# The small DMAs of the attention maxima move from SyncE to ScalarE

### What is the reference?

```python
x = _L0(x, ctx)                  # XA: layernorm(x + attn(x, ctx) @ Wo + bo), x (64, 256, 256), ctx (64, 120, 256)
def _L1(src, tgt, ...):          # src = ctx, tgt = x
    x = src + _mha(ln(src), ln(src), ..., enc_bias)          # ENC
    memory = x + relu(ln(x) @ ff1.T + b1) @ ff2.T + b2       # feed-forward A
    y = tgt + _mha(yn, yn, ..., causal_bias)                 # SA
    y = y + _mha(ln(y), memory, ..., cross_bias)             # CA
    return y + relu(ln(y) @ ff1.T + b1) @ ff2.T + b2         # feed-forward B
def _mha(...):
    scores = q @ k / sqrt(16) + bias
    out = softmax(scores) @ v
```

### What does the change do?

The step `mv` leaves SyncE's list. ScalarE, in its step `mt`, signals its copy, waits for that signal, and issues the four DMAs itself; the DMAs, their sizes and places are the same. TensorE's step `st` waits on the same semaphore, counted by ScalarE's step. The loads that SyncE does once at the start were tied in part to `mv`; `ahead_at_least` puts those up to number 6 ahead of the load of XA's output matrix.

```diff
 SP_ORDER = """
-    ldCT/1 ldXT/1 w.o.CA/4 w.q.XA/1 w.v.XA/1 w.o.SA/3 w.k.CA/3 w.q.CA/3 mv.ENC/2 w.v.ENC/2 w.q.SA/2 w.k.SA/2
-    w.o.ENC/2 w.v.CA/3 ldX/1 mv.XA/1 w.o.XA/1 w.v.SA/2 w.q.ENC/1 ldC/1 w.k.ENC/1 mv.CA/3 store/4 w.k.XA/0
-    mv.SA/2
+    ldCT/1 ldXT/1 w.o.CA/4 w.q.XA/1 w.v.XA/1 w.o.SA/3 w.k.CA/3 w.q.CA/3 w.v.ENC/2 w.q.SA/2 w.k.SA/2 w.o.ENC/2
+    w.v.CA/3 ldX/1 w.o.XA/1 w.v.SA/2 w.q.ENC/1 ldC/1 w.k.ENC/1 store/4 w.k.XA/0
 """
...
-        max_landed = {s[1]: signal(f"max_landed_{PRE[s[1]]}", SP_LAG, [s], 64) for s in SP if s[0] == "mv"}
+        max_landed = {a: signal(f"max_landed_{PRE[a]}", ACT_LAG, [("mt", a)], 64) for a in range(4)}
...
+            def ahead_at_least(s):
+                return 6 if s == ("w", "o", XA) else 0
...
-                        while n_loaded_once[0] <= n_matrix[0]:
+                        while n_loaded_once[0] <= max(n_matrix[0], ahead_at_least(s)):
...
-                    if kind == "mv":
-                        a = s[1]
-                        while n_loaded_once[0] <= {ENC: 6, XA: 6, SA: 8, CA: 12}[a]:
-                            ahead_of_matrix(n_loaded_once[0])
-                            n_loaded_once[0] += 1
-                        wait(sp, (act_done, ("mt", a), seq))
-                        settle(sp)
-                        for c in range(KC):
-                            for p in range(2):
-                                sp.dma_start(QT[a][16 * (1 - p):P:32, p, c, :], MT[a][2 * c + p:P:32, :]).then_inc(
-                                    max_landed[a]["sem"][SP_LAG[s]], 16)
-                        continue
...
-                        wait(pe, (max_landed[a], ("mv", a), seq), *(pair_free(x, it) for x in halves))
+                        wait(pe, (max_landed[a], ("mt", a), seq), *(pair_free(x, it) for x in halves))
...
                     elif kind == "mt":
                         nq = queries(a)
-                        i = copy(MT[a][:, 0:nq], b_[:, 0:nq])
+                        copy(MT[a][:, 0:nq], b_[:, 0:nq]).then_inc(act_done["sem"][ACT_LAG[s]], 1)
+                        wait(act, (act_done, s, seq))
+                        for c in range(KC):
+                            for p in range(2):
+                                act.dma_start(QT[a][16 * (1 - p):P:32, p, c, :], MT[a][2 * c + p:P:32, :]).then_inc(
+                                    max_landed[a]["sem"][ACT_LAG[s]], 16)
+                        continue
```

More of the change, by code:

```diff
@@ L376, in build @@
         beta_done = signal("beta_done", POOL_LAG, of(POOL, "affine"))
-        loaded = {s[0]: signal(s[0] + "_landed", SP_LAG, [s], 16) for s in SP if s[0] not in ("w", "mv")}
-        max_landed = {s[1]: signal(f"max_landed_{PRE[s[1]]}", SP_LAG, [s], 64) for s in SP if s[0] == "mv"}
+        loaded = {s[0]: signal(s[0] + "_landed", SP_LAG, [s], 16) for s in SP if s[0] != "w"}
+        max_landed = {a: signal(f"max_landed_{PRE[a]}", ACT_LAG, [("mt", a)], 64) for a in range(4)}
         matrix_in = [signal(f"matrix_landed{slot}_", SP_LAG, [s for s in SP if s[0] == "w" and matrix_slot(*s[1:]) == slot], 16)
```

### What did one profiled run look like?

How to read it: one execution, slowest core, us unless ns; L and a number is a source line. 1 busy time by engine, 2 the same in 40 slices (tenths; PEclk the granted TensorE clock), 3 DMA queues, 4 the chain that set the end, 5 groups by cost and what they waited for, 6 DMA issues and landing times.

```text
span 4603.2 us, 127229 instructions
## 1 busy us (share of the span) xinstructions
PE 4411.6 (96%) x46160; PEld 3265.0 (71%) x46160; DVE 3807.2 (83%) x6517; ACT 2653.5 (58%) x5569; POOL 916.0 (20%) x1295
## 2 busy tenths in 40 slices
PE   5899999999999999999999999999999999999997
PEld 3677777777777777777777777777777777777765
DVE  4788888888888888888888888888888888888884
ACT  2555556556556556656556556555565565565553
POOL 1212212212112112122122122122122121121220
PEclk7999999999999999999999999999999999999998
DMA  5222222222222222222222222222222222222220
GB/s 178 74 79 72 75 79 75 74 76 78 76 72 80 74 74 78 76 72 79 78 71 78 79 72 76 79 75 72 78 76 76 75 79 74 72 79 76 72 68 24
DMA packets 248566, 353.33 MB, mean 77 GB/s; under 512 B 49952, under 2 KB 116288, under 8 KB 247872
## 3 DMA queue, kind: packets, MB, share of 16 engines
q1 hardware_dynamic: 248080, 352.37, 26.2%
q10 hardware_dynamic: 432, 0.23, 0.0%
HBM read 331.97 MB, written 16.89 MB: 76 GB/s over the span
## 4 chain that ended last, share of the span: by engine, by line
PE 76%; DVE 15%; issue 5%; POOL 1%; SPq 1%; ACT 1%; DVEq 0%; DMA 0%; POOLq 0%; ACTq 0%
PE GP L680 16%; PE GP L672 16%; PE SC L742 10%; PE GP L812 10%; PE GP L787 9%; PE GP L800 5%; PE SC L723 4%; PE SC L710 3%; PE GP L665 2%; DVE PR L1021 2%; DVE OB L1041 2%; DVE OB L1046 2%; DVE PR L1028 2%; DVE X L991 1%; DVE st6D L976 1%
## 5 line engine op out<-in xcount | busy, mean ns | idle before, releaser
L855 ACT ACTIVATE PR<-PR 128x1024 f32<-128x1024 f32 (+2 forms) x768 | 796.5, 1063 | 672.2 <-DVE PR L1021 393.6
L680 PE MATMUL GP<-ff_sb,HID 128*128 128x256 f32 (+1 forms) x3072 | 709.4, 384 | 1.4 <-ACT HID L895 0.9
L680 PEld LDWEIGHTS GP<-ff_sb,HID 128*128 128x128 f32 (+1 forms) x3072 | 563.3, 188 | 99.4 <-issue 21.8
L812 PE MATMUL GP<-YTF,ff_sb 128*128 128x256 f32 x2048 | 488.9, 382 | 1.1 <-ACT YTF L838 1.1
L1010 DVE TENSOR_REDUCE NM_sa<-SC 128x4 bf16<-128x1024 f32 (+1 forms) x384 | 448.7, 1208 | 17.6 <-PE SC L723 17.6
L895 ACT ACTIVATE HID<-GP,col_sb 128x256 f32<-128x256 f32 (+1 forms) x1024 | 350.3, 427 | 140.5 <-PE GP L812 140.5
L812 PEld LDWEIGHTS GP<-YTF,ff_sb 128*128 128x128 f32 x2048 | 380.0, 191 | 49.0 <-ACT YTF L838 1.5
L1021 DVE TENSOR_TENSOR PR<-SC,tk_ca 120x1024 f32<-120x1024 f32 x256 | 301.6, 1220 | 93.8 <-PE SC L742 93.8
L1010 DVE TENSOR_REDUCE NM_ca<-SC 128x8 bf16<-128x960 f32 x256 | 284.5, 1153 | 69.2 <-PE SC L723 64.7
L1010 DVE TENSOR_REDUCE NM_xa<-SC 128x8 bf16<-128x960 f32 x256 | 284.4, 1152 | 60.9 <-PE SC L723 59.8
L1041 DVE STREAM_TRANSPOSE OB<-GP 128x512 f32<-128x512 f32 x448 | 315.7, 705 | 17.6 <-PE GP L787 17.5
(11 more groups left out here) (181 smaller groups left out, 8833.9 us busy)
## 6 DMA issues: line engine op xcount, KB each, us to landing
w_ring<-in_wm SPq DMA_DIRECT2D x1024, 256.0 KB, 2.7
XT<-in_x_t SPq DMA_DIRECT2D x64, 256.0 KB, 2.8
X<-in_x SPq DMA_DIRECT2D x64, 256.0 KB, 2.7
out<-YF SPq DMA_DIRECT2D x64, 256.0 KB, 2.2
CT<-in_ctxt_t SPq DMA_DIRECT2D x64, 120.0 KB, 2.1
C<-in_ctxt SPq DMA_DIRECT2D x64, 120.0 KB, 2.1
QT_xa<-MT_xa SPq DMA_DIRECT2D x256, 4.0 KB
QT_enc<-MT_enc SPq DMA_DIRECT2D x256, 1.9 KB
```

Of the source, the lines that this page charges most:

```text
L680: i = mm(b_[0:nt, D * t:D * (t + 1)], src[:, k, nt * t:nt * (t + 1)], w[:, k, :], start=k == 0, stop=k == n_k - 1)
L812: i = mm(b_[:, n * m:n * (m + 1)], ff1_sb[:, e, k, at:at + P], src[:, k, 0:n], start=k == 0, stop=k == KC - 1)
L855: nc.scalar.activation(dst, src, ACT.Exp).then_inc(p_ready["sem"][ACT_LAG[s]], 1)
```

### How long did it take before?

| what | value |
|---|---|
| time, median of 3 | 4606.52 us (4604.42 to 4607.47) |
| the profiled execution | 4605.05 us, span 4603.2 us |
| granted TensorE clock | 0.989 |
| PE busy | 4411.6 us (96%) |
| DVE busy | 3807.2 us (83%) |
| ACT busy | 2653.5 us (58%) |
| POOL busy | 916.0 us (20%) |
| chain that ended last | PE 76%, DVE 15%, issue 5%, ACT 1% |

### Faster or slower?

Run time went up by 7.5%.

| what | before | after |
|---|---|---|
| time, median | 4605.47 us (4604.07 to 4607.47, 4 runs) | 4953.75 us (4938.93 to 4962.41, 4 runs) |
| ratio | 1 | 1.0752 (95% interval 1.0739 to 1.0765) |
| the profiled execution | 4605.05 us, span 4603.2 us | 4938.93 us, span 4937.1 us |
| granted TensorE clock | 0.989 | 0.978 |
| PE busy | 4411.6 us | 4484.3 us |

The account below looks back on a forecast made before the run. TensorE, busy for 96% of the span, was taken to bound the kernel; 4.4 us a pass by 64 passes gives 282 us, less about 15 us at the start, net 267 us: 4872 us, between 4740 and 4945 us.

Parts of the forecast that it names:

- SyncE's relief brings nothing: SyncE drops four issues (2.15 us), but TensorE hardly ever waited for a matrix, so no time comes back there.
- ENC: 0.7 us a pass: Behind the copy for ENC: exponentials come about 1.4 us late, TensorE has some half a microsecond to spare; 0.7 us lost.
- XA: 1.7 us: Behind the copy for XA: a HID activation and YT_sa follow, closely queued, so about 1.7 us a pass reach TensorE.
- CA: nothing: Behind the copy for CA: ScalarE waited 3.35 us before its next activation anyway, so nothing is lost.
- SA: 2.0 us: Behind the copy for SA: TensorE's product follows directly on the delayed exponential, so 2.0 us a pass reach TensorE.
- The start: 15 us back: At the start: TensorE waited 15.3 us for XA's maxima behind SyncE's table loads; about 15 us may come back.
- Overlap with waits that TensorE has already: Time below forecast if TensorE's delays overlap with existing waits, 1.41 us a pass before the transposition of XN_D.
- A dearer issue on ScalarE: Time above forecast if one DMA issue costs ScalarE more than SyncE, where it took about 0.54 us.
- The strongest way to the other side: ScalarE's issues run beside its activations, holding none up; only the gain at the start is left: 4590 us.

### Why was the prediction right in its mechanism and wrong in its size?

The main cause: issuing a DMA holds up the engine that issues it. Four issues take ScalarE 2.1 us. Behind the copy for SA the next activation starts 2.73 us later than before, together with the wait for its own copy (0.14 us) and the turn of ScalarE's loop (0.43 us), which the copy and the activation had hidden. In three of four places of a pass TensorE, which sets the time, wants what that activation makes at once. A pass grew by 5.38 us (69.71 to 75.09), which is 344 us in 64 passes, and the kernel by 348 us, from 4605.47 to 4953.75 us. With the DMAs of CA alone moved, behind whose copy ScalarE waits 3.35 us anyway, the kernel took 4604.99 us against 4604.63 us: the same issues cost nothing there. With those of SA alone moved it took 4812.24 us, 208 us more.

The prediction was 4872 us (4740 to 4945), slower; the direction and the mechanism were right, the size was too small by 82 us. It added up what the delay behind each of the four copies of maxima (for ENC, XA, CA and SA) would cost TensorE in a pass.

- **SyncE's relief brings nothing.** Right: TensorE waited for a weight matrix 0.2 us in all before, and not at all after, so there was nothing to gain.
- **ENC: 0.7 us a pass.** Measured 0.69 us (22.78 to 23.47), but partly by luck: with ENC and XA moved and SA not, the same stretch grew by 1.34 us; 0.51 us of the difference is a wait of TensorE, because there a VectorE multiplication came 0.11 us behind a GpSimd operation and took 1.43 us in place of 0.42.
- **XA: 1.7 us.** Measured 1.34 us (18.22 to 19.55): TensorE waited 1.27 us for YT_sa, which the second activation behind the copy makes. The term was too large, as it took the activations behind the copy for queued closely; the first of them had waited 0.67 us for TensorE before, and that absorbed a part of the delay:

```profile
2323.37 0.84 ACT L895 ACTIVATE HID<-GP,col_sb 128x256 f32<-128x256 f32 x2 [0.67 <-PE GP L812]
```

- **CA: nothing.** Right: 10.57 us before and after, and the kernel with CA alone moved kept its time.
- **SA: 2.0 us. This is the step that failed.** Measured 3.35 us (18.14 to 21.50). Two terms make the difference of 1.35 us, 86 us in 64 passes. First, 0.55 us: the prediction took 2.2 to 2.3 us for the wait and the issues and let 0.2 to 0.3 us of it be absorbed; the activation came 2.73 us late and 2.55 us reached TensorE (the short stretches, 20.69 against 18.14 us). The 2.2 to 2.3 us themselves were right; what was left out is the turn of ScalarE's loop, which falls behind this copy and was hidden before. In the passes written out without a loop the activation starts 0.05 us after the last issue, inside the loop 0.48 us after it. With only the wait added to the kernel before, the activation came 0.57 us later, 0.43 us of it by this same turn, and the kernel took 4628.24 us, 24 us more. Second, 0.80 us on average is a cost that the prediction did not have at all: after TensorE's wait of 2.47 us the granted clock fell in every second pass, to 0.50 (1.2 GHz) for some 3 us, and those passes were 1.61 us longer (22.30 against 20.69). When the wait was filled with five matmuls that nobody needs, the clock stayed up (0.990 for the whole run), and the changed kernel went from 4953.75 to 4883.15 us, 71 us less.
- **The start: 15 us back.** TensorE's waits for the maxima of XA fell from 15.3 to 5.1 us and for those of ENC from 9.8 to 7.9 us, 12 us in all. The term was 3 us too large.
- **Overlap with waits that TensorE has already** was named as what could bring the time down. It gave little: its waits for XN_D, a layer norm's result, went from 93.1 to 84.6 us.
- **A dearer issue on ScalarE** was named as what could bring the time above the range. It is not what did: one issue took 0.51 us there and 0.50 us on SyncE.

In the profiled executions the kernel grew by 334 us, 67 more than the 267 forecast, and the terms account for that: SA's delay 35 us and the clock 51 us too little, XA 23 us too much, the start 3 us. The median grew by 348 us, since the profiled execution was the fastest of its four. Filling the wait took 55 us off the profiled execution and 71 off the median; what the slower executions lose besides, and a filled wait saves them, no trace shows.

The strongest way to the other side, that ScalarE's issues run beside its activations, did not come true: in the trace the activations behind the copies for ENC, XA and SA start 0.12, 0.11 and 0.49 us after the last issue ends. The Trainium skill, "DMA: Bandwidth & Descriptors", section "Issuing engines are not separate DMA queues", says that issuing on several engines at once only saves the sequencer's time, "which is usually small relative to the DMA itself". No row here shows how long these DMAs themselves took. In this case one issue takes 0.51 us for 4 KB, four of them 2.1 us, and where the engine that issues has something to do, that time is most of what the move costs.

That the changed kernel's runs spread over 23 us (4938.93 to 4962.41), and with the wait filled over 3 us (4880.9 to 4884.3), stays open. A low clock in more passes of one run than of another would be a reason, but the granted clocks of the four (0.978, 0.985, 0.982 and 0.983 at 4938.93, 4947.64, 4962.41 and 4959.86 us) do not bear it out: the fastest has the lowest.

### What carries over to other kernels?

Before a DMA moves to a computing engine, take the row of one issue times their number, add the wait for the engine's own result, and look behind each place. If the engine's next row is preceded by a wait at least that long, nothing is lost; here that was so in one place of four. If it is not, and the critical engine takes at once what that row makes, a part or most of the time is lost; here that was so in three. If the place is the last step of the engine's loop, add the turn of the loop (0.43 us here), which queued work may have hidden. When a delay makes the critical engine idle where it was busy all through, add what its clock may cost after the wait; a filler of needless matmuls shows in one run how much that is.

### What did the runs show of the hardware?

- An issue of a DMA of 4 KB takes 0.51 us on ScalarE's queue (median 508 ns for SA) and 0.50 us on SyncE's (495 ns): the price is the same, only who pays differs.
- A wait of ScalarE for the copy just ahead of it costs little by itself: the next activation began 0.39 us after the start of a copy of 0.35 us, where it was 0.25 us without the wait. At the end of ScalarE's loop the same wait made it 0.82 us, and four DMA issues there were followed by 0.48 us without an activation, against 0.05 us in passes written out without a loop. Which part of the loop's turn takes the time, no run shows.
- TensorE's granted clock fell to 0.50 after a wait of 2.47 us in one pass and did not in the next, after a wait of the same length; 16 matmuls took 1.91 us in the one and 1.06 us in the other. With SA alone moved it was not every second pass: of 21 stretches, six were 22.36 to 22.41 us long, two 23.6 us, and 13 some 20.74 us.
- VectorE's multiplication of two SBUF operands takes 0.42 us, and 1.43 us when it comes 0.11 us behind a GpSimd operation of 1.27 us: it ends 0.27 us after that one. The other way round GpSimd's operation, 0.02 us behind VectorE's, took 1.54 us in place of 1.27. The Trainium skill, "SBUF — State Buffer", section "SBUF: two separate sides", calls the port pair that the two engines share an exclusive lock, held for a whole instruction by whoever starts first; it names a VectorE operation with two SBUF inputs beside a GpSimd operation that reads SBUF, which is the case here. These rows agree in that the one that starts second is the one that is held up. So 0.13 us more of ScalarE's delay was followed by 0.51 us of TensorE's waiting in a pass.
